# Input ahead of weights, two pairs of banks for the maxima of stage 0, and two matmuls at the end of each slot whose results nobody reads

## The chip, the cores and the metric

The kernel runs on all 8 cores of one Trainium2 chip. Each core takes one sequence of the batch of eight, with its own copy of the weights, and no core waits for another. The time is that of the slowest core, in microseconds on the device. Lower is better.

A core has five engines with queues of their own: TensorE (PE in the profile, its weight loads apart as PEld), VectorE (DVE), ScalarE (ACT), GpSimd (POOL) and SyncE (SP, which here only starts transfers). PSUM, into which TensorE writes, has 8 banks of 512 fp32 columns per partition.

## The reference

For each sequence of 2048 tokens with 1024 channels:

```
q1,k1 = 16 heads x 4 ; q2,k2 = 16 heads x 8 ; v = 16 heads x 64     (of layernorm(x))
logits = (q1.k1) * (q2.k2) * (1/sqrt(32)),   causal mask,   softmax
x = x + (softmax @ v) @ Wo.T + bo
h = silu(layernorm(x) @ wg.T) * (layernorm(x) @ wu.T)               (3072 wide, int weights / 127)
x = x + h @ wd.T
```

The product of the two small score matrices is computed as one matmul per head over 32 products q1*q2 against k1*k2, with a 33rd row that subtracts the maximum of each query's row. So a first pass over all scores finds the maxima ("rounds of maxima"), and a second one makes the exponentials.

## The kernel before, in words

Tokens are cut into 4 chunks of 512. The program has two parts.

**The preamble** (from 0 to 170.85 us) works chunk by chunk, `c` = 0 to 3. `load_x` brings a chunk in two halves of 1 MB each; `cast` and `squares` make bf16 copies; `stats1` (L618, L621) averages them on TensorE into banks 0 and 1; DVE makes the variance and, with POOL, the normalised `xn`. `project` (L633) multiplies `xn` by three weights `wqk` into banks 4, 5 and 6, one weight after the other. Then 16 steps `j` follow: `expand` (L646 to L650) repeats rows of q and k, ACT copies (L905, L908), DVE multiplies into `Q33` or `K33` (L1040, L1042), and `values` (L666) makes v = xn @ Wv with `wv`. `stats1` of the next chunk stands right behind `project` of this one. In chunk 3, the first eight steps each also hold one round of maxima (`maxima`, L682, with its mask matmuls L696; `reduce_round`, L1009 on DVE), into banks 0 and 1. The transfers of `wqk` and `wv` are started by POOL (L532, L535); `wv` waits until the second half of x has landed, `wqk` for nothing.

**The slots.** After that come 320 slots: stage `c` treats query chunk `c`, for each of 8 head pairs `p` the `4(c+1)` key tiles `i`. Stage 0 has 32 slots in 8 groups of four. A slot is, on TensorE: `scores` (L730) into banks 0 and 1, one round of maxima (L682) for a head pair that comes some groups later, `weigh` (L749: probabilities times values into banks 4 and 5) of the slot before, and some units of fill (a unit is one matmul, or none), where a second round may stand between the two halves of the fill. ACT makes the exponentials (L928) and, once in a group, copies the weighed values (`read_weighed`, L937). DVE reduces each round (L1009), and does the reciprocals and scalings of finished head pairs (L1057, L1061, L1076, L1077). SP turns the maxima into rows of `Q33` by transfers, in this order in each group: turn the maxima of group G+1 (L466), sums of group G-1 to columns (L481, L482; it waits for L937), rows of group G+1 into `Q33` (L472, L473), then a load of the residual (L459). `scores` of a group's first slot waits for the two transfers of L472 and L473.

The fill is a list of sections, one for each stage, spread over its slots by their units. Stage 0 has only the six scaling matmuls ("rb") and the last four value tiles of chunk 3 ("val", 32 matmuls, L766, two in each of the last 16 slots). Stage 1 has the output projection of chunk 0 ("wo", L790), mean and squares (L801), pauses ("rest", "apply": units without a matmul) while the layer norm is computed, and then gate and up (L812) and down (L824). Fill writes to banks 6 and 7 in turn. All rounds of maxima write to banks 2 and 3, so each waits until DVE has reduced the one before.

Order on each engine is that of the program text; there is no scheduler.

## Time and profile before

| | |
|---|---|
| runs | 1211.41, 1212.84, 1235.88 us; median 1212.84 |
| the profiled execution | 1211.92 us, of which the span of the slowest core (core 1) 1210.4 us |
| spans of the 8 cores | 1201.1 to 1210.4 us, granted clock 0.958 to 0.965 |
| preamble | 0 to 170.85 us |
| stage 0, 32 slots | 170.85 to 244.51 us |
| stage 1, 64 slots | to 464.44 us |
| stage 2, 96 slots | to 743.82 us |
| stage 3, 128 slots, and the last section | to 1210.4 us |
| busy | PE 1090.6 us, DVE 637.0, ACT 550.1, POOL 433.2 |

Times in the profile are microseconds from the span's start. The granted clock of TensorE is given as a share of 2.4 GHz: 1.00 is 2.4 GHz, 0.50 is 1.2 GHz, and a value between them is a stretch that had both. An idle time in square brackets names what ended it.

### The profile page before, as it was taken

How to read it: one execution, taken by the hardware profiler on the slowest of the kernel's cores; microseconds unless marked ns; L12 is line 12 of the kernel's file. 1: busy time of each engine (PE TensorE's matmuls, PEld its weight loads, DVE VectorE, ACT ScalarE, POOL GpSimd, SP SyncE). 2: the span in 40 equal slices, each digit the busy share in tenths (PEclk: the TensorE clock that was granted, in tenths of full speed). 3: DMA queues.
4: the chain of work that ended last, by engine and by line, in shares of the span. 5: the costliest groups of instructions: out<-in, count | busy, mean ns of one | idle time of the engine just before them, and what ended most of it. 6: DMA issues, size and time to landing. Idle time of an engine off the chain costs nothing.

```text
span 1210.4 us, 20236 instructions; the slowest of 8 cores (1201.1 to 1210.4 us)
## 1 busy us (share of the span) xinstructions
PE 1090.6 (90%) x6240; PEld 439.4 (36%) x6240; DVE 637.0 (53%) x821; ACT 550.1 (45%) x732; POOL 433.2 (36%) x567
## 2 busy tenths in 40 slices
PE   2888878798999998988999999999999999989998
PEld 0333334333333333333333333333333333434343
DVE  2455666778555445765565556776666511441111
ACT  3455554444544432534555543555556555223310
POOL 1234500014544532143454432233333331266651
PEclk9799985987999999889999999999999999999999
DMA  8510241132788789755776874522222243444454
GB/s 213 124 70 1 38 81 32 31 63 47 127 122 135 122 139 188 137 98 123 134 145 125 213 167 133 106 88 89 72 81 80 74 155 114 131 148 144 144 157 122
DMA packets 70918, 136.51 MB, mean 113 GB/s; under 512 B 23264, under 2 KB 23392, under 8 KB 70560
## 3 DMA queue, kind: packets, MB, share of 16 engines
q0 software_dynamic: 41232, 107.77, 42.0%
q1 hardware_dynamic: 29584, 27.45, 7.6%
q8 instruction: 56, 0.92, 0.3%
q14 instruction: 46, 0.38, 0.1%
HBM read 142.32 MB, written 29.36 MB: 142 GB/s over the span
## 4 chain that ended last, share of the span: by engine, by line
PE 72%; DVE 12%; issue 7%; ACT 5%; DMA 3%; POOL 1%; SPq 0%; DVEq 0%; ACTq 0%; POOLq 0%
PE ps L812 26%; PE ps L824 10%; PE ps L749 10%; PE ps L730 7%; PE ps L682 5%; DVE mpart L1009 5%; PE ps L790 4%; PE ps L666 2%; PE ps L633 2%; ACT Pt L928 1%; DMA xf<-xT 1%; PE ps L696 1%; PE ps L801 1%; DVE xn L1000 1%; DVE actg L1098 1%
## 5 line engine op out<-in xcount | busy, mean ns | idle before, releaser
L1009 DVE TENSOR_REDUCE mpart<-ps 128x2 f32<-128x1024 f32 (+2 forms) x320 | 340.6, 1064 | 222.8 <-PE ps L682 136.0
L928 ACT ACTIVATE Pt<-ps 128x1024 bf16<-128x1024 f32 (+1 forms) x320 | 286.4, 895 | 291.5 <-PE ps L730 175.9
L812 PE MATMUL ps<-xn,ring 128*128 128x512 bf16 x1536 | 370.8, 381 | 25.8 <-DVE actg L1098 18.2
L812 PEld LDWEIGHTS ps<-xn,ring 128*128 128x128 bf16 x1536 | 145.7, 98 | 212.4 <-issue 55.3
L594 POOL DMA_DIRECT2D ring<-wscr x187 | 103.2, 552 | 300.2 <-PE ps L812 138.1
L824 PE MATMUL ps<-h,ring 128*128 128x512 bf16 x768 | 182.2, 382 | 1.8 <-DVE resid L1102 1.6
L749 PE MATMUL ps<-Pt,VO 128*128 128x512 bf16 (+3 forms) x640 | 181.8, 368 | 0.0
L682 PE MATMUL ps<-K,Q 33*128 33x512 bf16 (+3 forms) x640 | 118.2, 363 | 33.4 <-DVE mpart L1009 31.9
L1098 DVE SCALAR_TENSOR_TENSOR actg<-th,ps 128x512 f32<-128x512 f32 x96 | 65.8, 685 | 123.0 <-ACT th L966 122.7
L730 PE MATMUL ps<-Q,K 33*128 33x512 bf16 (+3 forms) x640 | 119.4, 369 | 10.1 <-ACT Pt L928 8.1
L563 POOL TENSOR_TENSOR h<-actg,cen 128x512 bf16<-128x512 f32 x96 | 122.6, 1278 | 3.4 <-ACT cen L963 1.8
L824 PEld LDWEIGHTS ps<-h,ring 128*128 128x128 bf16 x768 | 74.0, 98 | 89.9 <-issue 7.9
L963 ACT ACTIVATE cen<-ps 128x512 f32<-128x512 f32 x96 | 57.4, 598 | 75.8 <-PE ps L812 75.6
L966 ACT ACTIVATE th<-ps 128x512 f32<-128x512 f32 x96 | 57.4, 598 | 72.6 <-PE ps L812 72.3
L730 PEld LDWEIGHTS ps<-Q,K 33*128 33x128 bf16 x640 | 31.7, 93 | 146.8 <-issue 146.8
L596 POOL DMA_DIRECT2D ring<-wgT x40 | 23.0, 575 | 149.9 <-PE ps L790 110.5
L790 PE MATMUL ps<-attn,ring 128*128 128x512 bf16 x256 | 64.1, 394 | 2.7 <-DVE resid L1081 2.4
L749 PEld LDWEIGHTS ps<-Pt,VO 128*128 128x128 bf16 x640 | 39.5, 99 | 73.3 <-issue 61.5
L1102 DVE TENSOR_TENSOR resid<-resid,ps 128x512 f32<-128x512 f32 x32 | 21.9, 684 | 77.3 <-PE ps L824 77.3
L696 PE MATMUL ps<-maskrhs_sb,masklhs_sb 64*128 64x64 bf16 x1024 | 61.4, 199 | 0.0
L666 PE MATMUL ps<-wv,xn 128*128 128x512 bf16 x224 | 58.7, 379 | 0.0
L696 PEld LDWEIGHTS ps<-maskrhs_sb,masklhs_sb 64*128 64x128 bf16 x1024 | 51.2, 101 | 19.4 <-issue 3.5
(77 smaller groups left out, 859.9 us busy)
## 6 DMA issues: line engine op xcount, KB each, us to landing
ring<-wscr POOLq DMA_DIRECT2D x187, 256.0 KB, 3.2
wscr<-ring POOLq DMA_DIRECT2D x80, 256.0 KB, 5.6
ring<-wgT POOLq DMA_DIRECT2D x40, 256.0 KB, 5.2
ring<-wuT POOLq DMA_DIRECT2D x40, 256.0 KB, 5.2
ring<-wdT POOLq DMA_DIRECT2D x40, 256.0 KB, 5.2
xf<-xT SPq DMA_DIRECT2D x8, 1024.0 KB, 10.8
resid<-xT SPq DMA_DIRECT2D x32, 256.0 KB, 7.1
out<-resid SPq DMA_DIRECT2D x32, 256.0 KB, 3.9
```

The source lines that it names most:

```text
L563: e.tensor_mul(h[m], act_g[m % 2], cen[m % 2]).then_inc(h_mul, 1)
L594: e.dma_start(out=ring[slot], in_=wscr[k // 2][:, k % 2, :]).then_inc(ld_ring[slot], 16)
L666: mm = e.matmul(bank(2 + u % 2), xn[c % 2][:, k * 512 + t * 128:k * 512 + (t + 1) * 128], wv_sb[half][:, k * 512:(k + 1) * 512], start=(k ...
L682: mm = e.matmul(to[:, hh * 512:hh * 512 + wd], Q33[c][p][p0:p0 + 33, qt * 128:(qt + 1) * 128], K33[p][p0:p0 + 33, rd * 512:rd * 512 + wd], ...
L696: mm = e.matmul(to[:, c0:c0 + 64], masklhs_sb[r, m0:m0 + 128], maskrhs_sb[r, kind * 64:kind * 64 + 64], start=False, stop=(half == 1))
L730: mm = e.matmul(S_PS[:, hh * 512 + off:(hh + 1) * 512], K33[p][p0:p0 + 33, i * 128:(i + 1) * 128], Q33[c][p][p0:p0 + 33, off:512], start=T ...
L749: mm = e.matmul(PV[:, hh * 512 + off:(hh + 1) * 512], VO[:, v0:v0 + 128], Pt[n % 2][:, hh * 512 + off:(hh + 1) * 512], start=(i == 0), sto ...
L790: mm = e.matmul(fb, ring[t % RING][:, k * 128:(k + 1) * 128], attn[k], start=(k == 0), stop=(k == 7))
L812: mm = e.matmul(fb, ring[t % RING][:, k * 128:(k + 1) * 128], xn2[k], start=(k == 0), stop=(k == 7))
L824: mm = e.matmul(fb, ring[t % RING][:, k * 128:(k + 1) * 128], h[8 * j + k], start=(j == 0 and k == 0), stop=(j == 2 and k == 7))
L928: e.activation(Pt[n % 2].rearrange("p (a t) -> p a t", a=2)[:, :, off:512], S_PS.rearrange("p (a t) -> p a t", a=2)[:, :, off:512], AF.Exp ...
L1009: e.reduce_max(mpart[G % 2].rearrange("p (a x) -> p a x", a=2)[:, :, qt * 4 + rd:qt * 4 + rd + 1], frm.rearrange("p (a t) -> p a t", a=2)[ ...
```

## The change

- POOL starts the `wqk` transfers only once the first half of x chunk 0 has landed.
- `project` multiplies by the first two weights in turn, tile of `xn` by tile, and by the third afterwards.
- The eight rounds of maxima of the preamble move from steps 0 to 7 of chunk 3 to steps 4, 5, 14 and 15 of chunks 1 and 2, still into banks 0 and 1. Each waits for the variance of the next chunk, which is read from those banks, and `stats1(3)` waits for the first four reductions.
- The four late value tiles leave stage 0 and stand in stage 1's pause. The number of units of stage 1 stays 685: the matmuls take the place of empty units.
- In stage 0, users of banks (the rounds and the "rb" fill) take the pair 2, 3 and the pair 6, 7 in turn, and each waits for the reader of the one before the last instead of the last one.
- At the end of each slot of stage 0 but the last, two 128x512 matmuls go to the banks that the next round will overwrite. They wait as that round does; nothing reads them.

```diff
@@ section of stage 1 @@
-        s += [("rest", c, 21, 0, 16)]
-        s += [("apply", c, kt, 0, 6) for kt in range(8)]
+        s += [("val", 3, u, 8, 8) for u in (4, 5)]
+        s += [("apply", c, kt, 0, 4) for kt in (0, 1)] + [("val", 3, 6, 8, 8)]
+        s += [("apply", c, kt, 0, 4) for kt in (2, 3)] + [("val", 3, 7, 8, 8)]
+        s += [("apply", c, kt, 0, 4) for kt in (4, 5, 6, 7)]
...
 def section0():
-    s = [("rb", 0, m, 4, 1) for m in range(6)]
-    for k, (c, u) in enumerate(reversed(V_LATER)):
-        s.insert(6 - k, ("val", c, u, 8, 8))
-    return s
+    return [("rb", 0, m, 4, 1) for m in range(6)]
...
+    def round_banks(na):
+        if na < 8:
+            return S_PS
+        if ("round", na) in A0_NO and A0_NO["round", na] % 2 == 1:
+            return bank(6, 2)
+        return A_PS
+
+    def wait_round_read(e, na, user):
+        i = A0_NO.get(user)
+        if i is None:
+            if na > 0:
+                e.wait_ge(a_red, na)
+        elif i >= 2:
+            before = A0_USERS[i - 2]
+            if before[0] == "round":
+                e.wait_ge(a_red, before[1] + 1)
+            else:
+                wait_bank_read(e, before)
@@ gpsimd @@
+            e.wait_ge(ld_x[0], 16)
             for i, name in enumerate(("wqkT", "wq2T", "wk2T")):
@@ tensor @@
+                if c == 3:
+                    e.wait_ge(a_red, 4)
...
-                for n in range(3):
-                    if c == 0:
-                        e.wait_ge(ld_wqk[n], 16)
+                for ns in ((0, 1), (2,)):
                     for k in range(8):
-                        if n == 0:
-                            e.wait_ge(p_app, 8 * c + k + 1)
-                        mm = e.matmul(bank(4 + n), wqk_sb[n][:, k * 128:(k + 1) * 128],
...
+                        for n in ns:
+                            if c == 0 and k == 0:
+                                e.wait_ge(ld_wqk[n], 16)
+                            if n == 0:
+                                e.wait_ge(p_app, 8 * c + k + 1)
+                            mm = e.matmul(bank(4 + n), wqk_sb[n][:, k * 128:(k + 1) * 128],
...
-                    if c == 3 and j < 8:
-                        maxima(j // 4, j % 4, na, S_PS)
+                    if c in (1, 2) and j in A_STEPS:
+                        e.wait_ge(p_var, c + 2)
+                        maxima(na // 4, na % 4, na)
                         na += 1
...
                         n += 1
+                        if c == 0 and n < NS[0]:
+                            wait_round_read(e, na, ("round", na))
+                            for j in range(2):
+                                e.matmul(round_banks(na)[:, j * 512:(j + 1) * 512], avg_sb,
+                                         xn[1][:, j * 512:(j + 1) * 512], start=True, stop=True)
@@ vector @@
-                    if c == 3 and j < 8:
-                        reduce_round(j // 4, j % 4, na, S_PS)
-                        na += 1
                     if j == 3 and c + 1 < NCH:
                         variance(c + 1)
+                    if c in (1, 2) and j in A_STEPS:
+                        reduce_round(na // 4, na % 4, na)
+                        na += 1
```

Two places of TensorE's queue show what moves. The first is in stage 0, slots 11 and 12 (the last slot of head pair 2 and the first of head pair 3). L730 is `scores`, L682 a round of maxima, L696 masks, L749 `weigh`, L779 the scaling fill. Before:

```order
L730 MATMUL ps<-Q33_0_2_53,K33_2_45 128x128 x2
L696 MATMUL ps<-maskrhs_sb_197,masklhs_sb_196 128x64 x4
L682 MATMUL ps<-K33_5_48,Q33_0_5_56 128x256 x2
L696 MATMUL ps<-maskrhs_sb_197,masklhs_sb_196 128x64 x4
L749 MATMUL ps<-Pt_0_111,VO_83 128x256 x2
L682 MATMUL ps<-K33_5_48,Q33_0_5_56 128x384 x2
L696 MATMUL ps<-maskrhs_sb_197,masklhs_sb_196 128x64 x4
L730 MATMUL ps<-Q33_0_3_54,K33_3_46 128x512 x2
```

After (L775 is `scores`, L726 a round, L740 masks, L794 `weigh`, L916 the unread pair):

```order
L775 MATMUL ps<-Q33_0_2_53,K33_2_45 128x128 x2
L740 MATMUL ps<-maskrhs_sb_197,masklhs_sb_196 128x64 x4
L726 MATMUL ps<-K33_5_48,Q33_0_5_56 128x256 x2
L740 MATMUL ps<-maskrhs_sb_197,masklhs_sb_196 128x64 x4
L794 MATMUL ps<-Pt_0_111,VO_83 128x256 x2
L726 MATMUL ps<-K33_5_48,Q33_0_5_56 128x384 x2
L740 MATMUL ps<-maskrhs_sb_197,masklhs_sb_196 128x64 x4
L916 MATMUL ps<-xn_1_189,avg_sb_198 128x512 x2
L775 MATMUL ps<-Q33_0_3_54,K33_3_46 128x512 x2
```

The order of scores, rounds and weighing is the same; the pair L916 is new between a slot and the scores of the next.

The second place is TensorE in stage 1's pause, slots 13 to 15 of that stage, behind the squares (`rsq`). Before:

```order
L779 MATMUL ps<-ident_sb,dexp_96 128x128 x4
L730 MATMUL ps<-Q_1_1_60,K_1_44 128x384 x2
L696 MATMUL ps<-maskrhs_sb,masklhs_sb 128x64 x4
L682 MATMUL ps<-K_3_46,Q_1_3_62 128x512 x2
L749 MATMUL ps<-Pt_111,VO 128x512 x2
L730 MATMUL ps<-Q_1_1_60,K_1_44 128x256 x2
L696 MATMUL ps<-maskrhs_sb,masklhs_sb 128x64 x4
L682 MATMUL ps<-K_3_46,Q_1_3_62 128x512 x2
L696 MATMUL ps<-maskrhs_sb,masklhs_sb 128x64 x4
L749 MATMUL ps<-Pt_112,VO 128x384 x2
L730 MATMUL ps<-Q_1_1_60,K_1_44 128x128 x2
```

After (L829 is the scaling fill, L816 a late value tile):

```order
L829 MATMUL ps<-ident_sb,dexp_96 128x128 x4
L816 MATMUL ps<-wv_191,xn_189 128x512 x4
L775 MATMUL ps<-Q_1_1_60,K_1_44 128x384 x2
L740 MATMUL ps<-maskrhs_sb,masklhs_sb 128x64 x4
L726 MATMUL ps<-K_3_46,Q_1_3_62 128x512 x2
L794 MATMUL ps<-Pt_111,VO 128x512 x2
L816 MATMUL ps<-wv_191,xn_189 128x512 x10
L775 MATMUL ps<-Q_1_1_60,K_1_44 128x256 x2
L740 MATMUL ps<-maskrhs_sb,masklhs_sb 128x64 x4
L726 MATMUL ps<-K_3_46,Q_1_3_62 128x512 x2
L740 MATMUL ps<-maskrhs_sb,masklhs_sb 128x64 x4
L794 MATMUL ps<-Pt_112,VO 128x384 x2
```

Value matmuls now stand between slots that had no fill: 32 of them in seven slots.

## Rows read from the trace of the kernel before

**Rows 1.** The page, span in 40 slices: busy tenths, and TensorE's granted clock.

```profile
PE   2888878798999998988999999999999999989998
PEclk9799985987999999889999999999999999999999
```

**Rows 2.** Busy time by stretch, core 1: us, engines, PEclk (granted), DMA share, GB/s.

```profile
0.00:48.39 48.39, 21.38 (x56) 6.60 (x57) 14.00 (x22) 12.93 (x12) 7.18 (x11) 0.82 0.87 210
...
147.81:170.85 23.04, 18.49 (x113) 7.08 (x114) 17.73 (x26) 12.40 (x20) 2.42 (x5) 1.00 0.67 114
170.85:208.00 37.15, 29.75 (x272) 14.84 (x273) 22.15 (x36) 15.65 (x21) 0.00 (x0) 0.54 0.12 34
208.00:244.50 36.50, 28.76 (x248) 12.94 (x246) 25.92 (x37) 15.41 (x22) 0.00 (x0) 0.91 0.13 33
244.50:283.20 38.70, 36.85 (x223) 14.96 (x224) 28.33 (x42) 19.93 (x26) 8.28 (x13) 0.87 0.50 78
283.20:300.20 17.00, 11.80 (x67) 3.75 (x66) 14.53 (x17) 7.11 (x9) 7.81 (x7) 0.60 0.02 3
300.20:464.40 164.20, 155.07 (x967) 64.24 (x966) 85.07 (x110) 71.71 (x99) 74.44 (x104) 1.00 0.80 130
...
200.00:210.00 10.00, 8.16 (x69) 4.18 (x68) 6.54 (x11) 3.82 (x6) 0.00 (x0) 0.50 0.12 32
210.00:220.00 10.00, 7.81 (x62) 3.40 (x62) 6.11 (x10) 4.18 (x6) 0.00 (x0) 0.84 0.13 32
220.00:230.00 10.00, 8.40 (x77) 3.91 (x74) 7.37 (x10) 5.14 (x7) 0.00 (x0) 0.91 0.12 31
```

**Rows 3.** Waits in 170 to 246 us: who for whom, us in total, times, longest.

```profile
ACT Pt L928 <- PE ps L696: 32.7, 28, 2.9
...
DVE mpart L1009 <- PE ps L696: 19.0, 25, 1.5
PE ps L682 <- DVE mpart L1009: 13.4, 20, 1.1
...
PE ps L730 <- ACT Pt L928: 2.0, 4, 1.1
```

**Rows 4.** Timeline, one group of stage 0: start, us, engine, line, operation.

```profile
226.14 0.39 PE L730 MATMUL ps<-Q,K 33*128 33x512 bf16 x2
...
227.95 1.02 ACT L937 ACTIVATE un<-ps 128x1024 f32<-128x1024 f32 x1
...
231.10 0.63 SPq L473 DMA_DIRECT2D Q<-mrow  x1
...
235.16 0.39 PE L730 MATMUL ps<-Q,K 33*128 33x512 bf16 x2
```

**Rows 5.** Stage 0: transfers (KB, median us to landing); groups by form (busy us, mean ns).

```profile
dcol<-un SPq DMA_DIRECT2D x16, 2.0 KB, 2.0
...
L1009 DVE TENSOR_REDUCE mpart<-ps 128x2 f32<-128x768 f32 x8 | 7.7, 958 | 6.2 <-PE ps L696 6.2
```

**Rows 6.** Timeline of the preamble, chunk 0, in order of time.

```profile
18.36 1.91 ACT L874 ACTIVATE xsq<-xf 128x2048 bf16<-128x2048 f32 x1 [1.31 <-DMA xf<-xT]
...
23.98 1.89 POOL L542 CAST xb<-xf 128x2048 bf16<-128x2048 f32 x1 [3.73 <-DMA xf<-xT]
...
38.41 6.69 PE L633 MATMUL ps<-xn,wqk 128*128 128x512 bf16 x17 [0.81 <-DVE xn L1000]
...
39.97 1.91 ACT L874 ACTIVATE xsq<-xf 128x2048 bf16<-128x2048 f32 x1 [11.35 <-DMA xf<-xT]
...
48.39 0.38 PE L646 MATMUL ps<-qk,Eq_sb 128*128 128x512 bf16 x1
...
74.51 5.34 PE L633 MATMUL ps<-xn,wqk 128*128 128x512 bf16 x24 [1.16 <-DVE K L1042]
```

**Rows 7.** DMA queues (q0: POOL's, q1: SP's) in 2 to 10, 10 to 23 and 24 to 36 us: packets, MB, share of 16 engines.

```profile
q0 software_dynamic: 204, 0.39, 37.2%
...
q0 software_dynamic: 228, 0.40, 17.8%
...
q0 software_dynamic: 232, 1.77, 86.8%
q1 hardware_dynamic: 233, 0.46, 14.4%
```

**Rows 8.** Timeline, expansion steps 3 to 5 and 15 of chunk 1, project, chunk 3.

```profile
89.40 0.68 DVE L987 TENSOR_TENSOR rstd<-ps,rstd 128x512 f32<-128x512 f32 x1
89.62 0.38 PE L649 MATMUL ps<-qk,Ek_sb 128*128 128x512 bf16 x1
...
106.63 0.38 PE L649 MATMUL ps<-qk,Ek_sb 128*128 128x512 bf16 x1
...
109.25 5.34 PE L633 MATMUL ps<-xn,wqk 128*128 128x512 bf16 x24 [1.16 <-DVE K L1042]
...
160.40 0.39 PE L646 MATMUL ps<-qk,Eq_sb 128*128 128x512 bf16 x1
...
168.26 0.38 PE L649 MATMUL ps<-qk,Ek_sb 128*128 128x512 bf16 x1
```

More of the change, by code:

```diff
@@ L670, in values, with maxima @@
                     mm.then_inc(v_mm, 1)
-            def maxima(G, k, na, to):
+            def maxima(G, k, na):
                 c, p = G // 8, G % 8
@@ L844, in _ @@
                         if rounds:
-                            maxima(*rounds[0], na, A_PS)
+                            maxima(*rounds[0], na)
                             na += 1
@@ L854, in _ @@
                         for r in rounds[1:]:
-                            maxima(*r, na, A_PS)
+                            maxima(*r, na)
                             na += 1
@@ L1109, in _ @@
                         if rounds:
-                            reduce_round(*rounds[0], na, A_PS)
+                            reduce_round(*rounds[0], na)
                             na += 1
```

79 lines of the change are left out of this document (49 added, 30 removed).

## The prediction

> **What bounds the kernel now.** I read the slices of the page first [rows 1]: TensorE is busy 8 or 9 tenths of nearly every slice, but its granted clock falls at three places. One is in the first 48 us, one from about 174 to 211 us, and one around 290 us. Elsewhere the clock is full, so a change outside these places has TensorE's own work against it. The change touches just these three. The table by stretch [rows 2] sizes them: preamble chunk 0 (0.82), stage 0 first half (0.54) and second half (0.91), stage 1's pause (0.60). From 300.2 us on PE is busy 155.07 of 164.20 us at 1.00, and nothing of the change is there; I take it, and stages 2 and 3, as unchanged.
>
> Stage 0 takes 73.66 us (170.85 to 244.51), 9.2 us for each group of four slots. No engine fills it: DVE 48.07 us (22.15 + 25.92), ACT 31.06, PE 58.51 with the low clock in it. The waits [rows 3] show a relay: PE waits 13.4 us in 20 rounds for DVE to free banks 2 and 3, DVE waits 19.0 us in 25 rounds for PE to fill them, and ACT waits 32.7 us for scores that stand behind those rounds. PE waits for the exponentials only 2.0 us. So the single pair of banks and, in the first half, the clock bound this stage.
>
> **Stage 0: two pairs of banks and the unread pair.** Three chains limit a group once PE and DVE work at the same time.
>
> DVE: its work is unchanged (the value tiles were evicted by ACT): 48.07 / 8 = 6.0 us a group on average, and 25.92 / 4 = 6.5 in the second half, where more rounds are full width.
>
> TensorE: in 208 to 244.5 us it was busy 28.76 us for four groups at mostly full clock, with two value matmuls in each slot [rows 2]. The unread pair is of the same size and number, so that half is the sample of the new slot: 7.2 us a group, from which the overlap of matmul records makes less. It is not the bound if the clock stays up.
>
> SP's loop: rows of group G+1 are sent only behind the sums of G-1, which wait for L937 in the first slot of G. In the group at 226.14, the last of these transfers is issued at 231.10 [rows 4], and one of that kind lands 2.0 us later [rows 5]: 231.10 + 2.0 - 226.14 = 7.0 us from a group's scores to the earliest scores of the next. Before, the group took 9.02 us (to 235.16) and this was hidden.
>
> So the longest is 7.0, three chains are within a microsecond of each other, and each hand-over costs something: I take 7.2 us a group, 57.6 for the stage, **16.1 us less**. Ends: 6.6 a group if transfers land faster than the median (-20.9), and 8.0 if the chains add up (-9.7). What is late next is this loop of SP's transfers, and behind it DVE.
>
> The unread pair's own price: 62 matmuls. At full clock one is 5.34 / 24 = 0.22 us, together 13.8; at half clock 6.69 / 17 = 0.39 us, together 24.4 [rows 6]. They replace 32 value matmuls (7.1 or 12.6). I cost them at nothing, hidden in what PE waits per group (13.4 us for DVE before, and the 7.0 us loop now), as long as the clock is up. Their benefit is the clock itself. In the first half PE had no fill and 0.54; in the second it had the value pairs and 0.91 [rows 2]. What stands behind the pair is the next slot's scores; its wait is for the round before last, which DVE has then finished or is just finishing.
>
> Against the second pair of banks speaks a measurement in the Trainium skill, TensorE: Matmul & The Clock Gate, "HAM oscillation — how this bites in real kernels": PSUM double buffering gave its matmul kernel no further gain. By it the 16.1 us would be near zero. The 13.4 us of PE waiting for L1009 say that this kernel is another case.
>
> **Preamble, x ahead of weights.** Before the second half of x chunk 0 landed (18.36), the weights took 37.2% of the DMA engines over 8 us and 17.8% over 13 [rows 7]: 3.0 + 2.3 = 5.3 us. Taking them out brings x and the chain to `xn` 5.3 us forward at most. But chunk 0's expansion also stands behind `stats1(1)`, and that needs the second half of chunk 1, whose squares start at 39.97 [rows 6]. While `wv` streams, SP's queue gets as many packets as POOL's (233 against 232) but a fourth of the bytes. The bytes in all are the same, so x chunk 1 ends about when it did, and its first half (23.98) falls behind `wv` too. Then: squares end at 41.9, and 8 matmuls of `stats1` follow, at 0.22 or 0.39: expansion starts at 43.6 or 45.0 instead of 48.39. Interleaving `project` takes 8 half-clock matmuls (3.1 us) off the tail at 38.41 to 45.1, which is what lets `stats1` be the last; it gives nothing beyond that. As PE now idles before 41.9, some first steps may run at the low clock. **-2.5 us**; ends -5.5 (chunk 1 lands 1 us earlier, clock up) and +1 (late x, and a long low clock).
>
> **Preamble, rounds of maxima moved.** Chunk 3: steps 0 to 7 with rounds took 160.40 - 147.81 = 12.6 us [rows 2, 8]; without, a step takes (168.26 - 160.40) / 7 = 1.12, eight of them 9.0. Off: 3.6. Added in chunks 1 and 2: steps 14 and 15 are on DVE's path, since `project` waits for the last multiply [rows 8]. The reduction at step 14 (768 wide, 0.96 by its mean in stage 0 [rows 5]) delays it by 0.95. At step 4, PE waits for the variance, which ended at 89.40 + 0.68 = 90.08 where PE went on at 89.62, about 0.5, and does 0.3 more; the normalising behind starts 0.8 later. 2 x 1.75 = 3.5. **Net -0.1**, ends -2 and +1.5. SP's two turns come earlier and wait for nothing new.
>
> **Stage 1: value tiles in the pause.** 283.2 to 300.2 is 17.0 us with PE 11.80 busy at 0.60, 5.2 idle. 32 matmuls come in. At full clock they are 7.1 and the 11.8 shrinks to about 7.5, together 14.6, and with what remains of waiting 16: **-1.0**. Ends: -3 if all waits are covered; at the low clock 12.6 against 5.2 idle, +7.4. ACT's four evictions more lie in its idle time (7.11 of 17.0 busy).
>
> **Sum.** 16.1 + 2.5 + 0.1 + 1.0 = 19.7. The profiled execution is 1211.92, so 1192.2; the median of the runs is 0.92 above it: **1193 us**.
>
> **Rivals.**
> A. *All ends good*: SP's transfers land quickly, chunk 1 lands early, the pause is filled at full clock: 20.9 + 5.5 + 0.1 + 3 = 29.5, 1183. For it: 6.5 us of DVE is the only hard limit left in stage 0. Against: three chains rarely run at their own minimum together.
> B. *The second pair of banks gives nothing*: PE's 13.4 us move to waits for exponentials, because scores and rounds remain in one order on PE, and stage 0 stays at 73.7. Only 3.6 is left: 1209. For it: ACT's exponential of one slot and the scores of the next share banks 0 and 1. Against: the 2.0 us that PE waits for it now [rows 3].
> C. *The clock stays low*, and the result is slower. At half clock, the first half's 29.75 us of PE take 32 more matmuls at 0.39: 42.2 us against 37.15; the second half would lose its value pairs and get these, but at the low clock the same 42.2 against 36.5. Stage 0: +10.8; the pause at the low clock +7.4; less 2.6 of the preamble: 1228. It decides if the clock of stage 0 is under about 0.6. For it: PE was busy 29.75 of 37.15 us at 0.54, so being busy alone did not raise it. Against: the value pairs began at 208, and the clock went from 0.50 in 200 to 210 us to 0.84 and 0.91 in the next two tens [rows 2].
> The Trainium skill, same page, "What's actually happening", has the clock set by how busy PE has been; by that, a PE busy 80% and still slow would be no candidate for help by more matmuls, and C would be likelier. The value pairs in the second half are the nearer sample.
> D. *x chunk 1 much later*: its first half waits for all of `wv`, and the preamble loses what it gained, +2 instead of -2.5, with stage 0 as forecast: 1198.
>
> **Chances.** Forecast (1187 to 1197) 0.45; D and a stage 0 of 7.5 to 8 us a group (1197 to 1206) 0.20; A 0.17; B 0.11; C 0.07. About 2% is what a measurement of this kernel can tell from no change: faster means under 1188.6, slower over 1237. A and the low edge of the forecast give faster 0.26; slower is only the far side of C with a disturbed start, 0.03; the rest, 0.71, is within. Range for 8 in 10: 1181 (a little under A) to 1208 (D, and B's near side); C and half of B are left out.
>
> **What the profile would show.** Right: clock of stage 0 at 0.9 or more from its second group on; groups of about 7.2 us; waits of PE for L1009 gone, and in their place waits of the first scores of a group for Q33's rows; x chunk 0 cast at 13 and expansion at 44 to 45; PE busy in stage 1's pause at 0.9 clock. Wrong if stage 0 exceeds 64 us, if its clock is under 0.6, or if the expansion of chunk 0 starts after 48.4.

## The result, and the profile after

| | before | changed |
|---|---|---|
| median of the runs | 1212.12 us | 1199.86 us |
| lowest and highest | 1211.25, 1235.88 | 1197.38, 1201.09 |
| profiled execution, span of its slowest core | 1211.92, 1210.4 (core 1) | 1197.38, 1195.8 (core 2) |
| granted clock of the cores | 0.958 to 0.965 | 0.975 to 0.984 |

The ratio is 0.9899 with a 95% interval of 0.9886 to 0.9912: 1% faster, 12.3 us by the medians, where 1193 us (19.7 us faster) was forecast. This is clear of the interval, but less than the 2% that the prediction took as what can be told from no change. A few single executions, 1235.88 among them, ran longer at a lower granted clock whatever the kernel; ratios leave them out, medians do not, so kernels are compared by their ratios below.

Where the time went, by the starts of the slots in the traces, as medians over the 8 cores in us:

| | before | changed | difference | forecast |
|---|---|---|---|---|
| preamble | 168.9 | 166.4 | -2.5 | -2.6 |
| stage 0 (slots 0 to 31) | 73.6 | 63.6 | -10.0 | -16.1 |
| stage 1, slots 32 to 43 | 36.6 | 38.6 | +2.0 | 0 |
| stage 1, slots 44 to 51 (the pause) | 22.8 | 23.3 | +0.5 | -1.0 |
| rest of stage 1 | 160.7 | 160.8 | +0.1 | 0 |
| stage 2 | 277.1 | 276.0 | -1.1 | 0 |
| stage 3 and the last section | 466.5 | 465.2 | -1.3 | 0 |

The last two rows hold no change, and in twelve further kernels with the same code there they came out at 273.9 to 277.0 and 464.9 to 466.9. So I don't count them to the change; the other rows sum to -9.9.

The page of the changed kernel, span in 40 slices, busy tenths of TensorE and its granted clock (compare [rows 1]):

```profile
PE   3888988898999998988999999999999999999998
PEclk8899989889999999999999999999999999999999
```

The 5 of slice 7 and the 7 of slice 10 of before are gone. Stage 0 of the changed kernel, one row for each group of four slots, core 4 (columns as in [rows 2]: us, PE, PEld, DVE, ACT, POOL busy, PEclk, DMA share, GB/s):

```profile
165.78:172.91 7.13, 5.58 (x69) 2.62 (x70) 3.79 (x6) 2.81 (x4) 0.00 (x0) 1.00 0.12 37
172.91:179.97 7.06, 5.87 (x72) 2.86 (x72) 4.15 (x9) 3.62 (x5) 0.00 (x0) 1.00 0.07 12
179.97:187.15 7.18, 6.49 (x75) 3.09 (x75) 5.93 (x11) 3.73 (x5) 0.00 (x0) 1.00 0.23 64
187.15:195.26 8.11, 6.78 (x75) 3.06 (x75) 6.08 (x10) 3.73 (x5) 0.00 (x0) 1.00 0.20 54
195.26:203.51 8.25, 6.58 (x72) 2.88 (x72) 6.46 (x12) 3.73 (x5) 0.00 (x0) 1.00 0.15 39
203.51:211.89 8.38, 6.42 (x67) 2.82 (x67) 6.86 (x10) 3.73 (x5) 0.00 (x0) 1.00 0.14 38
211.89:219.32 7.43, 6.54 (x63) 2.71 (x64) 6.90 (x12) 3.73 (x5) 0.00 (x0) 1.00 0.12 31
219.32:225.95 6.63, 5.92 (x66) 2.62 (x66) 5.75 (x8) 3.73 (x5) 0.00 (x0) 1.00 0.10 21
```

This core had full clock throughout and took 60.17 us. The first three groups take 7.1 to 7.2 us, as forecast, the fourth to sixth 8.1 to 8.4, which was not, and the last two 7.4 and 6.6. DVE is not full even there (6.86 of 8.38), nor is PE (6.42). The seven other cores lost the clock for a while. The slowest core, 2, over stage 0, and over stage 1 up to the pause, the pause, and behind it:

```profile
166.36:231.96 65.60, 55.85 (x550) 24.36 (x550) 45.89 (x70) 28.81 (x39) 0.00 (x0) 0.90 0.14 34
231.96:270.00 38.04, 34.51 (x205) 13.62 (x202) 28.51 (x43) 17.94 (x24) 5.86 (x11) 0.87 0.49 81
270.00:290.00 20.00, 17.53 (x130) 7.48 (x129) 15.25 (x19) 11.51 (x16) 9.91 (x8) 1.00 0.07 12
290.00:454.00 164.00, 154.17 (x959) 63.78 (x957) 84.78 (x109) 70.91 (x99) 74.71 (x104) 1.00 0.82 130
```

By the trace's record of the granted clock, stage 0 had 0.0 us at half clock on core 4 (60.2 us long), 3.4 on cores 1 and 5 (61.7), 6.8 on core 0 (63.1), 10.2 on core 7 (64.2) and 13.7 on cores 2, 3 and 6 (65.6 and 65.7). So a microsecond at half clock cost (65.6 - 60.2) / 13.7 = 0.39 us in this kernel. In the kernel before, stage 0 had 37.5 to 44.4 us at half clock.

Who waits for whom in stage 0, core 4 (us in total, times, longest; compare [rows 3]):

```profile
ACT Pt L984 <- PE ps L740: 32.0, 31, 2.4
DVE mpart L1066 <- PE ps L740: 10.0, 14, 1.3
PE ps L916 <- DVE mpart L1066: 5.1, 9, 0.9
PE ps L829 <- DVE mpart L1066: 2.8, 4, 1.0
PE ps L775 <- DVE K L1099: 1.6, 1, 1.6
```

PE's wait of 13.4 us for the reductions is down to 5.1 + 2.8, and it is now the unread pair (L916) and the scaling fill (L829) that wait, with the next slot's scores behind them. ACT still waits 32 us for scores. No wait of PE for the rows of `Q33` is there: SP's loop, which I had put next, was not reached. Three signs of the prediction did not come: the waits for the reductions went down and are not gone, no wait for `Q33`'s rows took their place, and stage 0 is over 64 us on four of the eight cores, the slowest among them.

### The profile page after: what moved, and what is told of

Read it like the earlier page. It is cut to its first block, busy times and chain, and to the rows that moved or that the text cites. A ratio compares the mean times of both kernels' runs of the same rounds, so it can differ in the third digit from the quotient of the medians.

```text
span 1195.8 us, 20402 instructions; the slowest of 8 cores (1184.9 to 1195.8 us)
## 1 busy us (share of the span) xinstructions
PE 1089.2 (91%) x6302; PEld 436.6 (37%) x6302; DVE 639.4 (53%) x821; ACT 548.7 (46%) x732; POOL 432.7 (36%) x567
## 4 chain that ended last, share of the span: by engine, by line
PE 73%; DVE 10%; issue 6%; ACT 4%; DMA 4%; POOL 1%; SPq 1%; DVEq 0%; ACTq 0%; POOLq 0%
PE ps L862 26%; PE ps L874 11%; PE ps L794 10%; PE ps L775 7%; PE ps L726 5%; DVE mpart L1066 5%; PE ps L840 4%; DMA xf<-xT 3%; PE ps L710 2%; PE ps L676 1%; PE ps L851 1%; PE ps L740 1%; ACT Pt L984 1%; PE ps L916 1%; DMA dcol<-un 1%
## 5 line engine op out<-in xcount | busy, mean ns | idle before, releaser
L794 PE MATMUL ps<-Pt,VO 128*128 128x512 bf16 (+3 forms) x640 | 176.9, 359 | 0.3 <-ACT un L993 0.3
L726 PE MATMUL ps<-K,Q 33*128 33x512 bf16 (+3 forms) x640 | 114.2, 351 | 21.9 <-DVE mpart L1066 20.1
L775 PE MATMUL ps<-Q,K 33*128 33x512 bf16 (+3 forms) x640 | 116.6, 360 | 6.7 <-ACT Pt L984 4.9
L775 PEld LDWEIGHTS ps<-Q,K 33*128 33x128 bf16 x640 | 31.3, 93 | 144.0 <-issue 144.0
L794 PEld LDWEIGHTS ps<-Pt,VO 128*128 128x128 bf16 x640 | 38.8, 98 | 71.3 <-issue 60.1
L840 PE MATMUL ps<-attn,ring 128*128 128x512 bf16 x256 | 62.2, 386 | 0.2 <-issue 0.2
L740 PE MATMUL ps<-maskrhs_sb,masklhs_sb 64*128 64x64 bf16 x1024 | 57.0, 192 | 0.0
L740 PEld LDWEIGHTS ps<-maskrhs_sb,masklhs_sb 64*128 64x128 bf16 x1024 | 47.6, 97 | 18.0 <-issue 1.6
```

The source lines that it names most:

```text
L726: mm = e.matmul(to[:, hh * 512:hh * 512 + wd], Q33[c][p][p0:p0 + 33, qt * 128:(qt + 1) * 128], K33[p][p0:p0 + 33, rd * 512:rd * 512 + wd], ...
L740: mm = e.matmul(to[:, c0:c0 + 64], masklhs_sb[r, m0:m0 + 128], maskrhs_sb[r, kind * 64:kind * 64 + 64], start=False, stop=(half == 1))
L775: mm = e.matmul(S_PS[:, hh * 512 + off:(hh + 1) * 512], K33[p][p0:p0 + 33, i * 128:(i + 1) * 128], Q33[c][p][p0:p0 + 33, off:512], start=T ...
L794: mm = e.matmul(PV[:, hh * 512 + off:(hh + 1) * 512], VO[:, v0:v0 + 128], Pt[n % 2][:, hh * 512 + off:(hh + 1) * 512], start=(i == 0), sto ...
L840: mm = e.matmul(fb, ring[t % RING][:, k * 128:(k + 1) * 128], attn[k], start=(k == 0), stop=(k == 7))
```

## The experiments

Line numbers in the profiles below are each kernel's own. Where nothing else is said, "stage 0" is the median over the cores.

### Without the unread pair

```diff
-                        if c == 0 and n < NS[0]:
-                            wait_round_read(e, na, ("round", na))
-                            for j in range(2):
-                                e.matmul(round_banks(na)[:, j * 512:(j + 1) * 512], avg_sb,
-                                         xn[1][:, j * 512:(j + 1) * 512], start=True, stop=True)
```

> The changed kernel without the two unread matmuls and their wait. Theory 1 (the pair pays through the clock): the first half of stage 0 falls back to a granted clock near 0.5 as in the kernel before (0.54), stage 0 takes 68 to 72 us instead of 60 to 66, and the ratio to the kernel before is 0.994 to 0.997 (it was 0.990 with the pair). Rival (the two pairs of banks bring all, and the pair is in PE's way, since the next slot's scores stand behind it): stage 0 takes 58 to 61 us and the ratio is 0.986 to 0.989.

Measured: 1198.14 us, ratio 0.9886 (0.9867 to 0.9906), not to be told from the change. Stage 0 took 63.6 us, as with the pair: the clock fell as in theory 1, but the time is under its 68 to 72 us and over the rival's 58 to 61. Four of its eight groups on core 1, the third, fourth, sixth and last:

```profile
179.47:187.34 7.87, 7.48 (x74) 3.45 (x71) 6.10 (x12) 3.73 (x5) 0.00 (x0) 0.50 0.24 47
187.34:195.29 7.95, 7.65 (x72) 3.49 (x70) 5.97 (x10) 3.73 (x5) 0.00 (x0) 0.50 0.23 45
203.80:212.84 9.04, 7.44 (x60) 3.07 (x58) 6.74 (x11) 3.73 (x5) 0.00 (x0) 0.50 0.19 47
221.32:229.42 8.10, 7.69 (x60) 3.09 (x58) 6.58 (x8) 3.73 (x5) 0.00 (x0) 0.50 0.13 33
```

The clock was half for 62.2 of the 63.6 us, although PE was busy 7.48 of 7.87 us in the third group. The pair brings the clock and costs as much as the clock gives back. By halves of the stage, slots 0 to 15 took 29.5 us without the pair and 31.1 with it, slots 16 to 31 34.1 and 32.6: the pair loses 1.6 and then gains 1.5.

So the 10.0 us of stage 0 are not the pair's. They are not all the second pair of banks' either, since the late value tiles left this stage as well. In the kernel before, these tiles stood in slots 16 to 31 only. Slots 0 to 15 had none in either kernel, and there the banks alone differ: 34.2 us before, 29.5 here, both mostly at half clock (31.2 and 28.1 us of it). The third and fourth group of the kernel before, core 1, against the first two rows above:

```profile
186.51:195.51 9.00, 7.76 (x73) 3.73 (x71) 6.18 (x11) 3.84 (x5) 0.00 (x0) 0.50 0.14 38
195.51:205.02 9.51, 7.94 (x72) 3.86 (x70) 6.27 (x11) 3.84 (x5) 0.00 (x0) 0.50 0.13 35
```

At the same clock they are 1.13 and 1.56 us longer. The second pair of banks is thus shown to give 4.7 us in the first half of the stage, of which the first group has 1.0; that group may owe some of it to the rounds that moved in the preamble. The 5.3 us of the second half (39.4 before, 34.1 here) belong to the banks and to the tiles' leaving together, and no run parts them; the last experiment prices the tiles.

### One unread matmul in place of two

```diff
-                            for j in range(2):
+                            for j in range(1):
```

> The changed kernel with one unread matmul a slot instead of two. Theory 1 (clock): more and longer stretches at half clock, stage 0 at 64 to 68 us, ratio 0.991 to 0.994. Rival (half of the pair is enough for the clock, and the second one only stands in the way): no more half-clock stretches than now, stage 0 at 59 to 63 us, ratio 0.986 to 0.989.

Measured: 1201.78 us, ratio 0.9926 (0.9909 to 0.9943): slower than with none, as the intervals don't overlap, if barely (one ends at 0.9906, the other begins at 0.9909). Stage 0 took 67.4 us, as in theory 1, but its cores parted. The sums over stage 0 and one group of each, cores 1 and 0:

```profile
178.50:185.25 6.75, 5.89 (x71) 2.96 (x72) 5.79 (x10) 3.73 (x5) 0.00 (x0) 1.00 0.20 53
...
sum 58.78, PE 46.06 PEld 21.74 DVE 45.74 ACT 28.82 POOL 0.00; mean PE 5.76 PEld 2.72 DVE 5.72 ACT 3.60 POOL 0.00
```

```profile
216.36:226.16 9.80, 9.03 (x57) 3.40 (x59) 7.47 (x12) 3.73 (x5) 0.00 (x0) 0.50 0.13 33
...
sum 66.98, PE 55.59 PEld 24.77 DVE 46.26 ACT 28.93 POOL 0.00; mean PE 6.95 PEld 3.10 DVE 5.78 ACT 3.62 POOL 0.00
```

Core 1 lost the clock for 3.4 us only and took 58.8 us. With two unread matmuls and the same 3.4 us, this core took 61.7. So, by this one pair of executions, the second one of each slot costs 2.9 us of stage 0 at full clock: 31 matmuls of about 0.22 are 6.8 us, of which two fifths were on the path and not hidden. The other cores lost the clock for 24 to 41 us and took 64.0 to 68.3. Here a microsecond at half clock cost (68.3 - 58.8) / (41.0 - 3.4) = 0.25 us, not 0.39: the price of the clock depends on what else stands in the stage. One matmul is the worst of the three: paid for, and mostly without the clock.

### The pair, with single banks

```diff
-A0_NO = {user: i for i, user in enumerate(A0_USERS)}
+A0_NO = {}
...
-                                if k < len(SECTIONS[0]) + 2:
-                                    e.wait_ge(a_red, N_ROUNDS0)
```

> The changed kernel with the rounds of stage 0 in banks 2 and 3 alone, and the unread pair there too, waiting for the round before. Theory 1 (banks and clock each carry a part): the clock is up, but PE and DVE take turns; stage 0 at 68 to 72 us, ratio 0.993 to 0.997. Rival A (the clock alone made the gain): stage 0 at 60 to 65 us, ratio 0.989 to 0.992. Rival B (with the pair's wait in the relay it is slower than before): stage 0 over 74 us, ratio over 0.998.

Measured: 1236.66 us, ratio 1.0208 (1.0193 to 1.0223), stage 0 at 100.5 us. Its waits in stage 0, core 0:

```profile
ACT Pt L981 <- PE ps L740: 70.6, 32, 5.3
DVE mpart L1063 <- PE ps L740: 40.5, 27, 2.3
PE ps L913 <- DVE mpart L1063: 19.7, 25, 1.8
```

The pair (L913) now waits for the round just written, in front of the next scores, so all three engines take turns. This is rival B, and far beyond its 74 us. The clock was half for 65 of the 100 us in spite of the pair. The two additions are therefore not independent: the pair is only bearable with two pairs of banks, and the banks don't need the pair.

### The preamble's first part alone

On the kernel before: POOL waits for x's first half, and `project` takes the first two weights in turn.

```diff
+            e.wait_ge(ld_x[0], 16)
             for i, name in enumerate(("wqkT", "wq2T", "wk2T")):
...
-                for n in range(3):
+                for ns in ((0, 1), (2,)):
```

> The kernel before with only the weights behind x and the interleaved projection. Forecast's step: the first scores come 2.5 us earlier and all else stays, ratio 0.998. Rival: the moved rounds of maxima carry part of the 2.6 us that the preamble gained, then this gives 1 us or less, ratio 0.999 to 1.000.

Measured: 1209.87 us, ratio 0.998 (0.997 to 0.999). The preamble took 165.2 us for 168.9, which is -3.7, all of it before the first expansion (42.8 for 46.5); everything from there to the slots took the same as before. The gain at the end, 2.4 us by the ratio, is of the same size. So moving x ahead gave 3.7, more than the 2.5 forecast, and since the whole change has only 2.5 in the preamble, the moved rounds cost 1.2.

### Late value tiles with one matmul of eight

```diff
-                                mm = e.matmul(fb, xn[c % 2][:, k * 512 + t * 128:k * 512 + (t + 1) * 128],
-                                              wv_sb[half][:, k * 512:(k + 1) * 512],
-                                              start=(k == 0), stop=(k == 7))
                                 if k == 7:
+                                    mm = e.matmul(fb, xn[c % 2][:, k * 512 + t * 128:k * 512 + (t + 1) * 128],
+                                                  wv_sb[half][:, k * 512:(k + 1) * 512],
+                                                  start=True, stop=True)
```

> The changed kernel where each of the four late value tiles has one of its eight matmuls (so late values are not the reference's) and seven empty units. Stage 1's pause took 19.1 us before and 18.2 now, but the four slots ahead and behind it grew. If the value matmuls cost PE time there (28 left out at 0.22 is 6.2 us), stage 1 gets 2 to 6 us shorter, ratio 0.985 to 0.988. If they are hidden and keep the clock up, the half-clock stretch of 13.7 us returns and stage 1 stays or gets up to 1 us longer, ratio 0.990 to 0.991.

Measured: ratio 0.99 (0.9866 to 0.9933), not to be told from the change. The pause took 22.0 us for 23.3, with 20.5 us of stage 1 at half clock for 10.2. So 28 matmuls fewer give 1.3 us in the pause, between the two cases expected: 6.2 us of work at full clock is mostly hidden there. That this is partly because it brings the clock back is likely, as the half-clock stretch did return without it, but its worth was not measured apart.

### wv behind x chunk 1

```diff
-            e.wait_ge(ld_x[1], 16)
+            e.wait_ge(ld_x[3], 16)
```

> The changed kernel with the value weights started only when the second half of x chunk 1 has landed instead of chunk 0's. Theory (the expansion of chunk 0 waits for x chunk 1, which shares the DMA engines with the value weights): x chunk 1 lands by 28 us instead of 38.9, the expansion starts at 40 to 41.5 instead of about 44, ratio 0.986 to 0.988. Rival (the value weights are late in their turn, the first at about 38 and the second at about 45 us, and the value matmuls wait): the same ratio as the changed kernel, 0.990, or up to 0.992.

Measured: 1200.55 us, ratio 0.9906 (0.988 to 0.9931): no gain, and the first expansion stood at 42.8 us as before. But the transfer had done what it should. In the changed kernel, core 1, chunk 1's second half was squared from 39.37 us on, and everything stood behind that (start, us, engine, line, operation):

```profile
23.49 1.92 POOL L580 CAST xb<-xf 128x2048 bf16<-128x2048 f32 x1 [8.45 <-DMA xf<-xT]
23.58 2.38 DVE L1054 TENSOR_TENSOR xf<-xf,mean 128x512 f32<-128x512 f32 x1
...
39.37 1.91 ACT L930 ACTIVATE xsq<-xf 128x2048 bf16<-128x2048 f32 x1 [14.01 <-DMA xf<-xT]
...
43.17 0.38 PE L690 MATMUL ps<-qk,Eq_sb 128*128 128x512 bf16 x1
```

With wv behind, the same core:

```profile
25.70 1.91 ACT L930 ACTIVATE xsq<-xf 128x2048 bf16<-128x2048 f32 x1 [1.10 <-DMA xf<-xT]
...
26.45 0.69 DVE L1056 TENSOR_TENSOR xn<-xf,rstd 128x512 bf16<-128x512 f32 x1
27.06 4.38 DVE L1054 TENSOR_TENSOR xf<-xf,mean 128x512 f32<-128x512 f32 x1
27.14 3.75 POOL L580 CAST xb<-xf 128x2048 bf16<-128x2048 f32 x2
...
42.54 0.38 PE L690 MATMUL ps<-qk,Eq_sb 128*128 128x512 bf16 x1
```

The squares came 13.7 us earlier, and their work was off the path. But POOL's two casts for chunk 1 now ran in the middle of chunk 0's normalisation, and DVE's subtraction of the mean, normally 0.69 us, took 4.38 us, until the casts were done. In the changed kernel one cast does the same at 23.49, with 2.38 us. The Trainium skill (SBUF — State Buffer, "Who interferes with whom") says that a DVE instruction with two SBUF inputs contends with a GpSimd instruction that reads SBUF, over a pair of ports that is an exclusive lock; the trace agrees, with 4.38 us against 0.69.

### More unread matmuls

One in each of the 16 steps of chunk 3, and a pair behind each of four slots of stage 1:

```diff
+                    if c == 3:
+                        e.wait_ge(a_red, 8)
+                        e.matmul(bank(j % 2), avg_sb, xn[1][:, 0:512], start=True, stop=True)
...
+                        if NS[0] < n < NS[0] + 5:
+                            e.wait_ge(a_red, N_ROUNDS0)
+                            e.wait_ge(f_free[1], 3)
+                            for j in range(2):
+                                e.matmul(F_PS[1], avg_sb, xn[1][:, j * 512:(j + 1) * 512], start=True, stop=True)
```

> The changed kernel with unread matmuls at two more places: one in each of the 16 steps of chunk 3's expansion, and a pair behind each of the second to fifth slots of stage 1, where there is no fill. Theory (the half-clock stretches at the start of stage 0, 3.4 to 6.8 us, and around the start of stage 1, 10 to 14 us, come from too little work on PE just before): both go, stage 0 loses 1.5 us and stage 1 loses 1.5 to 2.5 us, ratio 0.986 to 0.988. Rival (these places are bound by DVE and ACT, not by PE): no half-clock stretch, but the same time, 0.990, or slower by what PE does more.

Measured: 1200.54 us, ratio 0.9897 (0.9861 to 0.9932). Stage 0 had 10.2 us at half clock for 8.5, stage 1 the same 10.2, and slots 32 to 43 took 39.6 us for 38.6. The theory held on few cores: in stage 1 two of the eight had 3.4 us at half clock and the other six still 10.2 us, and at the start of stage 0 three cores had no such stretch, against one in the changed kernel. On most cores more matmuls just ahead did not keep the clock, and the extra ones cost 1.0 us by the median.

### The unread matmuls in other slots of a group

The first kernel has 2, 4, 2 and 0 in the four slots of a group, the second 2, 3, 1 and 0.

```diff
-                        if c == 0 and n < NS[0]:
+                        if c == 0 and n < NS[0] and (2, 4, 2, 0)[i]:
...
-                            for j in range(2):
+                            for j in range((2, 4, 2, 0)[i]):
+                                j = j % 2
```

> The changed kernel with the same number of unread matmuls in a group of four slots, 8, but 2, 4, 2 and 0 behind its slots instead of 2 each. Theory (the full clock is worth something, and the pair gives it back because the next slot's scores stand behind it; behind the second slot PE waits anyway for ACT, which copies the weighed values there): stage 0 at 59 to 61 us with the clock up, ratio 0.986 to 0.988. Rival (DVE sets the pace of stage 0 at full clock): stage 0 as with the pair, 60 to 66 us, ratio 0.989 to 0.991.

> The same with 2, 3, 1 and 0 unread matmuls, 6 in a group. Theory of the place: as fast as 2, 4, 2, 0 or 1 us faster where the clock stays up, ratio 0.985 to 0.988. Rival (what counts is how many there are, as with one a slot, where seven of eight cores fell to half clock for 24 to 41 us): half-clock stretches of 20 us or more, stage 0 at 64 us or more, ratio 0.991 to 0.993.

Measured: 1203.5 us, ratio 0.9934 (0.991 to 0.9958), stage 0 68.6; and 1204.75 us, ratio 0.9937 (0.9917 to 0.9957), stage 0 69.1. Both are slower than the change. Two groups of the first, core 0:

```profile
179.94:186.60 6.66, 6.21 (x75) 3.15 (x76) 4.94 (x8) 3.73 (x5) 0.00 (x0) 1.00 0.19 52
...
215.93:226.22 10.29, 8.09 (x69) 3.23 (x66) 7.76 (x12) 3.84 (x5) 0.00 (x0) 0.83 0.12 32
```

An early group is shorter than any of the changed kernel's before the last, and the later ones are up to 2.9 us longer. The clock explains part: stage 0 had 15.4 and 23.9 us at half clock for 8.5, which at the changed kernel's 0.39 is an estimated 2.7 and 6.0 us of the 5.0 and 5.5. For the second kernel, which came out as its rival said, this would be enough; the first's other 2.3 us I did not pin down. Both theories of the place are refuted. An even pair in each slot is the best placement of those tried.

### The casts of chunk 1 later

With `wv` behind x chunk 1, as above, POOL holds the casts of chunk 1 back until chunk 0 is normalised:

```diff
-            e.wait_ge(ld_x[1], 16)
+            e.wait_ge(ld_x[3], 16)
...
+                if c == 1:
+                    e.wait_ge(p_app, 8)
```

> The changed kernel with the value weights behind x chunk 1, and POOL's casts of chunk 1 behind the last normalising multiply of chunk 0. Theory (with the value weights late, x chunk 1 landed at 25.6 instead of 38.9 us, but both casts on POOL then fell into DVE's normalising, where one subtraction took 4.38 us instead of 0.69, and gave it back): the multiply chain ends 3.7 us earlier, the expansion of chunk 0 starts at 38.5 to 39.5 instead of 42.7, ratio 0.986 to 0.988. Rival (the chain is bound elsewhere, for example by the value weights, of which the second lands at 41.6): 0.990, and waits of PE for the value weights appear.

Measured: 1195.33 us, ratio 0.9857 (0.9836 to 0.9878), the lowest of all, with an interval clear of the change's. Core 1:

```profile
30.04 0.68 DVE L1056 TENSOR_TENSOR xf<-xf,mean 128x512 f32<-128x512 f32 x1
...
31.66 3.91 PE L678 MATMUL ps<-xn,wqk 128*128 128x512 bf16 x10 [0.38 <-DVE xn L1058]
31.78 3.73 POOL L580 CAST xb<-xf 128x2048 bf16<-128x2048 f32 x2 [3.85 <-DVE xn L1058]
...
38.87 0.38 PE L692 MATMUL ps<-qk,Eq_sb 128*128 128x512 bf16 x1
```

All subtractions take 0.68 or 0.69 us, the casts lie beside PE's projection, and the expansion starts at 38.87. The preamble took 162.2 us for 166.4. Taken with "wv behind x chunk 1", the transfer alone gave nothing, since the casts moved with it, and both together gave 4.2 us. The casts alone were not held back in any run; in the changed kernel the second half of chunk 1 lands at 39.37, so they could hardly have helped there, but this is argued and not shown.

### The same, without the unread pair

> The same without the unread pair. If preamble and stage 0 are independent, it has the gain of the preceding kernel and the ratio of the kernel without the pair: 0.9886 less 0.003, 0.985 to 0.987, and stage 0 at 63.6 us on all cores at half clock. If the earlier start of stage 0 changes the clock in it, stage 0 moves by more than 1 us.

The edit is that of the last experiment and of the first. Measured: 1196.37 us, ratio 0.9867 (0.9846 to 0.9887), with 61.6 us of stage 0 at half clock and stage 0 at 63.5. This is the first experiment once more on another base, with the same answer: with and without the pair the times cannot be told apart (0.9857 and 0.9867).

### The late value tiles back in stage 0

One tile in slots 18, 22, 26 and 30, in the two pairs of banks, and stage 1's pause without them:

```diff
-        s += [("val", 3, u, 8, 8) for u in (4, 5)]
-        s += [("apply", c, kt, 0, 4) for kt in (0, 1)] + [("val", 3, 6, 8, 8)]
...
+        s += [("rest", c, 21, 0, 16)]
+        s += [("apply", c, kt, 0, 6) for kt in range(8)]
...
-    SHARE0.append(SHARE0[-1] + (1 if _n >= 8 and _n % 4 == 0 else 0))
+    SHARE0.append(SHARE0[-1] + (1 if _n >= 8 and _n % 4 == 0 else 0) + (8 if _n in (18, 22, 26, 30) else 0))
```

> The changed kernel with the late value tiles taken out of stage 1's pause and put back into stage 0, in the two pairs of banks with the rounds: one tile (8 matmuls) in the third slot of each of the last four groups. Unread pairs as in the change. In those four groups of the changed kernel's core without low clock PE idles 1.67, 1.96, 0.89 and 0.71 us (8.25, 8.38, 7.43, 6.63 us with 6.58, 6.42, 6.54, 5.92 busy). Theory (the pause is the better place, as PE has room there and stage 0 has little left): 8 matmuls at 0.22 are 1.77 us; the first two groups hide about half of it, the last two almost nothing, stage 0 +3 to +5 us, the pause -0.5: 1202.5 to 1204.5, ratio 0.992 to 0.994. Rival 1 (all hidden, or they keep the clock up in the groups where it fell, 3.4 us at half clock costs about 1.3 each): 1198.5 to 1199.9, ratio 0.989 or less. Rival 2 (a tile delays the next scores and the chain through ACT and DVE behind it, and the clock falls): stage 0 +8 or more, ratio over 0.996.

Measured: 1205.07 us, ratio 0.9939 (0.9921 to 0.9956); stage 0 69.7 to 69.9 us on every core, slots 44 to 51 22.7. Stage 0 is 6.1 us longer, between the theory's 5 and the 8 of rival 2. What rival 2 said of the chain is what happened, but the clock did not fall. The last four groups, core 4:

```profile
198.86:208.84 9.98, 8.15 (x78) 3.67 (x79) 6.46 (x12) 4.33 (x6) 0.00 (x0) 1.00 0.13 32
208.84:218.96 10.12, 7.89 (x75) 3.61 (x76) 6.87 (x10) 4.33 (x6) 0.00 (x0) 1.00 0.12 31
218.96:228.06 9.10, 8.19 (x70) 3.47 (x71) 6.97 (x12) 4.33 (x6) 0.00 (x0) 1.00 0.13 34
228.06:236.39 8.33, 7.52 (x73) 3.39 (x74) 5.76 (x8) 4.33 (x6) 0.00 (x0) 1.00 0.13 34
```

Against the same groups of the changed kernel, also at 1.00 (8.25, 8.38, 7.43, 6.63), each is longer by 1.73, 1.74, 1.67 and 1.70 us. Eight matmuls at 0.22 are 1.77. So a tile is paid in full in every group, in those where PE had idled 1.67 and 1.96 us just as in those where it had 0.89 and 0.71. This is the clearest reading of the stage: PE's idle time lies in front of the instructions that wait for DVE, and work put between two scores does not fall into it but delays the relay behind it.

It also corrects the account of the change. Of the 10.0 us by which stage 0 got shorter, about 6 come back with the value tiles, so with the tiles in place the two pairs of banks and the unread pair together gave only 3.9 us (73.6 to 69.7). Moving the tiles was a main part of the gain. The tiles stand more closely here than in the kernel before (eight matmuls in one slot of four, not two in each), so how much they cost there is not exactly known.

## Why the prediction held within its range, and was 7 us off

The 1199.86 us lie within the range of 1181 to 1208, and in the part from 1197 to 1206 that had a chance of 0.20, with "a stage 0 of 7.5 to 8 us a group" as its reason. That reason came (60.2 to 63.6 us are 7.5 to 8.0 a group); its companion D did not, as the cast of x chunk 1's first half started at 23.49 and did not fall behind `wv`. Some of the nearness is luck: 2.4 of the 12.3 us came in stages that the change does not touch, and x ahead of the weights gave 1.2 more than forecast, which hid part of what stage 0 missed.

**Stage 0, two pairs of banks.** That the waits for L1009 bound the stage was right. That they would go was half right, as 7.9 of 13.4 us stayed. Rival B, that the banks give nothing, was wrong: in slots 0 to 15, where the two kernels differ in nothing else, the kernel without the pair is 4.7 us faster than the kernel before. The Trainium skill (TensorE: Matmul & The Clock Gate, "HAM oscillation — how this bites in real kernels") reports no further gain from PSUM double buffering for its kernel; here the measurement differs, with 4.7 us.

**The step that failed is the price of the unread pair.** I wrote "I cost them at nothing, hidden in what PE waits per group" and "their benefit is the clock itself". The term of the sum was 16.1 us and measured 10.0. Two things are in the gap. At full clock, core 4 took 60.2 us, 2.6 more than my 57.6; the second unread matmul of each slot alone costs 2.9 at that clock, and eight value matmuls put in the same kind of place cost 1.73 of 1.77. The pair is partly on the path, because the next scores stand behind it. The other 3.4 us (63.6 - 60.2) is the clock, which fell anyway on seven of eight cores, for 3.4 to 13.7 us. I had counted on the pair to settle the clock; it settled it in part, and the stage without it is as fast at half clock.

My minimum of three chains also missed how the chains join. SP's loop of 7.0 us was not reached; no PE wait names `Q33`'s rows. With one unread matmul a slot, core 1 had groups of 6.75 to 6.84 us, under that loop. The first three groups of the changed kernel did take 7.1 us. The fourth to sixth take 8.1 to 8.4, with PE at 6.4 to 6.8 busy and DVE at 6.1 to 6.9: neither is full, each waits for the other in turn. "8.0 if the chains add up" was my slow end (-9.7), and that size came, though at full clock the mean is 7.5 a group and the rest is the clock. Two readings under this sum were off as well. The stretch from 208 us on holds 3.7 groups and not 4, as the fifth group starts at 205.02; the last four groups had 27.94 us of DVE, 7.0 a group and not 6.5, so DVE was level with SP's loop and not behind it. And the 2.0 us to landing are those of `dcol`, as no landing time is shown for the rows of `Q33`.

**Rival C** did not meet its condition: stage 0's clock was 0.90 even on the slowest core. Its price, 84 us, was not tested as such, but the nearest rows speak against it. With one unread matmul a slot, cores at half clock for 41.0 us took 68.3, and without the pair the clock was half for nearly all of the stage, which took 63.6. I had priced it as if every PE record lengthened the path by its own length, from a stage whose banks were single. Matmul records overlap (one 128x512 by itself is 0.38 us, 24 in a row are 5.34 [rows 6]), and with two pairs of banks PE was busy 57.55 of 63.82 us on core 1 and still fed DVE.

**x ahead of weights.** Right in its mechanism: chunk 0 landed at 9.8 and 13.1 us, chunk 1's second half was squared from 39.37 (forecast: as before, 39.97 [rows 6]), `stats1(1)` stood last, and core 1's expansion started at 43.17 (43.6 forecast at full clock). The gain was 5.2 us on core 1, but 3.7 by the median of cores, as core 1 was one of the latest before (48.4 against 45.7 to 48.4). I forecast 2.5, less than either start that I had worked out gives (4.8 at 43.6, 3.4 at 45.0), to allow for first steps at half clock. What I had not seen is that the cast on POOL takes part in this chain.

**Rounds of maxima moved.** Chunk 3 gave 4.5 us (3.6 forecast), chunk 2 cost 1.35 and chunk 1 4.3 (1.75 each forecast): +1.2 in all and not -0.1. Of chunk 1's 4.3, some 1.6 are the clock: `project` behind it took 6.9 to 7.0 us on six of the eight cores, with a stretch at half clock in it, and 5.34 on the other two, where the chunk cost 2.7. The kernel without the pair has the same preamble, and there six cores had 5.34 and two 6.9 to 7.0, so this changes from one execution to the next. On core 1, PE had just waited 1.76 us for the reduction of step 14, a wait that I had priced on DVE alone:

```profile
105.95 0.39 PE L726 MATMUL ps<-K,Q 33*128 33x512 bf16 x2 [1.76 <-DVE mpart L1066]
106.16 0.24 PE L740 MATMUL ps<-maskrhs_sb,masklhs_sb 64*128 64x64 bf16 x4
106.71 7.03 PE L676 MATMUL ps<-xn,wqk 128*128 128x512 bf16 x24 [0.31 <-DVE K L1099]
```

**The first slots of stage 1** were taken as unchanged, and cost 2.0 us. Slot 32 is 1.4 longer by the median of the cores, and 1.65 on core 4, where it took 4.63 us for 2.98. Its round waits here, core 4:

```profile
225.51 1.23 DVE L1066 TENSOR_REDUCE mpart<-ps 128x2 f32<-128x1024 f32 x1 [0.34 <-PE ps L726]
...
227.49 1.22 DVE L1066 TENSOR_REDUCE mpart<-ps 128x2 f32<-128x1024 f32 x1
228.85 0.61 PE L726 MATMUL ps<-K,Q 33*128 33x512 bf16 x2 [2.53 <-DVE mpart L1066]
```

The same round in the kernel before, core 1:

```profile
245.77 0.61 PE L682 MATMUL ps<-K,Q 33*128 33x512 bf16 x2 [0.87 <-DVE mpart L1009]
```

Two pairs of banks let PE run up to two rounds ahead of DVE. When the rounds go back to one pair, PE has to wait 2.53 us, in place of 0.87, until DVE has worked off the last of stage 0. Part of what stage 0 gained was only moved behind it. The kernel with single banks agrees: its slot 32 took 3.4 us, against 4.3 by the median here. Slot 36 is 0.7 longer by the median; why, I did not pin down.

**Values in the pause.** The clock came up to 1.00 there, as forecast, and 17.53 of 20.00 us are busy. The stretch that I had forecast (283.2 to 300.2 us, slots 45 to 50) did better than the -1.0: it went from 17.1 to 14.6 us. But slot 44 before it grew by 1.6, as the first four value matmuls stand there, and slot 51 behind it by 1.3, so that slots 44 to 51 cost +0.5. The step that missed here is the stretch: I had bounded it too narrowly. In stage 0, where the tiles came from, they cost 6 us when they were put back with two pairs of banks, so this part of the change was worth more than my sum shows: I had credited it to no term, and what it gave stands in the 16.1 of stage 0.

In sum, against 19.7 forecast: stage 0 6.1 less, the first slots of stage 1 2.0, the pause 1.5, the moved rounds 1.3 less, x ahead 1.2 more, which leaves 10.0; with 2.4 in stages that the change doesn't touch it is 12.4, and 12.3 was measured.

## What to carry to other kernels

Idle time of an engine in a relay is no room for filler: ask what stands behind the new instruction on its queue, and charge its full length if the next link does; eight matmuls cost 1.73 of their 1.77 us in a group with 1.96 us idle. A second pair of banks is worth trying before anything that is meant for the clock. Each of several changes made together should be taken out once: here the unread pair gave nothing that can be measured, and the moved value tiles, put back last, turned out to be worth about 6 us that would else have been put down to the banks. When a transfer is moved forward, look at which engines its arrival sets going, and whose work that lands on.
